# Masked search on VectorE, one operation behind each root, and Silu gates for two of four tiles

## What was changed

In the cross-attention the mask is no longer added by a matmul into the score bank. The scores are computed negated; one VectorE operation for each of the four 128-column groups adds the positive mask, writes the sum to SBUF and gives its minimum. The exponential then reads SBUF, in place, with scale -1; the probabilities have four buffers instead of three. A score bank waits for the search instead of the exponential.

In the feed-forward block, 127/max is prepared ahead of each root, and one operation behind the root gives the quantisation factor; the other factors are computed later (worth_x, worth_h). The square on ScalarE takes the factor in, the scaling of x2 moves to ScalarE (without the mean, which the next normalisation takes out), and so does the scaling of the second half of each hidden tile. The last two tiles use Silu on ScalarE and one product on VectorE. The order of the steps on every engine is written anew.

```diff
-        xmask = sb("xmask", [S, B, WIN], BF16)
+        xmask = sb("xmask", [R, B, WIN], BF16)
...
                     if k >= 2:
-                        pe.wait_ge(s_xexp, k - 1)
-                    mm(o[0:R, :], identd[:, :], xmask[:, b, :].unsqueeze(1).broadcast_to([S, 4, WIN]), start=True, stop=False)
+                        pe.wait_ge(s_xmax, k - 1)
                     for i in range(4):
-                        last = mm(..., ka[:, b, :], start=False, stop=(i == 3))
+                        last = mm(..., ka[:, b, :], start=True, stop=True)
...
                 def xmaxima(k):
                     v.wait_ge(s_xs, k + 1)
-                    if k >= 3:
-                        v.wait_ge(s_xexp, k - 2)
-                    nc.vector.tensor_reduce(xmax[:, k % 3, :], bank[4 + k % 2][0:R, :].rearrange("p (h k) -> p h k", h=4), AXX, ALU.max, negate=True).then_inc(s_xmax, 1)
+                    if k == 0:
+                        v.wait_ge(s_mask, 1)
+                    if k >= 4:
+                        v.wait_ge(s_xptp, k - 3)
+                    for i in range(4):
+                        last = nc.vector.tensor_tensor_reduce(xprob[:, k % 4, i, :], bank[4 + k % 2][0:R, i * WIN:(i + 1) * WIN], xmask[:, k // 2, :],
+                                                              1.0, -2.0 * NEG, ALU.add, ALU.min, accum_out=xmin[:, k % 4, i:i + 1])
+                    last.then_inc(s_xmax, 1)
...
                     for i in range(4):
-                        last = nc.scalar.activation(xprob[:, k % 3, i, :], bank[4 + k % 2][0:R, i * WIN:(i + 1) * WIN], ACT.Exp,
-                                                    bias=xmax[:, k % 3, i:i + 1], accum_out=xsum[:, k % 3, i:i + 1])
+                        last = nc.scalar.activation(xprob[:, k % 4, i, :], xprob[:, k % 4, i, :], ACT.Exp,
+                                                    bias=xmin[:, k % 4, i:i + 1], scale=-1.0, accum_out=xsum[:, k % 3, i:i + 1])
...
+                link(nc.vector.reciprocal(fs[:, t, 6:8], fs[:, t, 2:4]))
+                link(nc.vector.tensor_scalar(fs[:, t, 6:8], fs[:, t, 6:8], 127.0, None, ALU.mult))
 
             def quant_x(t):
+                f = fs[:, t, :]
+                v.wait_ge(s_rstd[1], t + 1)
+                link(nc.vector.scalar_tensor_tensor(f[:, 8:10], rstd[:, 1, t, 1:2].broadcast_to([R, 2]), 127.0 / 1e-4, f[:, 6:8], ALU.mult, ALU.min))
...
-                link(nc.vector.tensor_scalar(f[:, 4:6], f[:, 2:4], root, 1e-4, ALU.mult, ALU.max))
-                link(nc.vector.reciprocal(f[:, 6:8], f[:, 4:6]))
-                link(nc.vector.tensor_scalar(f[:, 8:10], f[:, 6:8], root, 127.0, ALU.mult, ALU.mult))
...
-                normal(1, t, res[:, t % 2, :], x2[:, t, :], s_x2)
...
+            def scale_x2(t):
+                act.wait_ge(s_rstd[1], t + 1)
+                nc.scalar.activation(x2[:, t, :], res[:, t % 2, :], ACT.Copy, scale=rstd[:, 1, t, 0:1]).then_inc(s_x2, 1)
+
+            def scale_h(k):
+                t = k // 2
+                act.wait_ge(s_qh, t + 1)
+                nc.scalar.activation(hg[:, t % 2, 1, 0:512], hg[:, t % 2, 1, 0:512], ACT.Copy, bias=MAGIC, scale=fs[:, t, 26:27]).then_inc(s_hq[1], 1)
...
+SILU = 4
...
-                nc.scalar.activation(th[...], bank[up_banks(k)[0]][0:R, :], ACT.Tanh, scale=fs[:, k // 2, 14:15]).then_inc(s_th, 1)
+                nc.scalar.activation(th[...], bank[up_banks(k)[0]][0:R, :], ACT.Silu if k >= SILU else ACT.Tanh, scale=fs[:, k // 2, 14:15]).then_inc(s_th, 1)
...
-                link(nc.vector.scalar_tensor_tensor(th[:, k % 2, :], th[:, k % 2, :], 1.0, u[0:R, :], ALU.add, ALU.mult))
+                if k < SILU:
+                    link(nc.vector.scalar_tensor_tensor(th[:, k % 2, :], th[:, k % 2, :], 1.0, u[0:R, :], ALU.add, ALU.mult))
                 nc.vector.tensor_tensor(hraw[:, t % 2, hf * 512:(hf + 1) * 512], th[:, k % 2, :], w[0:R, :], ALU.mult).then_inc(s_h, 1)
...
             def quant_h(t):
                 f = fs[:, t, :]
                 v.wait_ge(s_rr3, t + 1)
-                link(nc.vector.tensor_tensor(f[:, 23:24], f[:, 22:23], f[:, 15:16], ALU.mult))
-                link(nc.vector.tensor_scalar(f[:, 24:25], f[:, 18:19], f[:, 23:24], 1e-4, ALU.mult, ALU.max))
-                link(nc.vector.reciprocal(f[:, 25:26], f[:, 24:25]))
-                link(nc.vector.tensor_scalar(f[:, 26:27], f[:, 25:26], f[:, 23:24], 127.0, ALU.mult, ALU.mult))
+                nc.vector.scalar_tensor_tensor(f[:, 26:27], f[:, 22:23], f[:, 20:21], f[:, 25:26], ALU.mult, ALU.min).then_inc(s_qh, 1)
...
+            def worth_h(t):
+                f = fs[:, t, :]
+                link(nc.vector.tensor_tensor(f[:, 23:24], f[:, 22:23], f[:, 15:16], ALU.mult))
+                link(nc.vector.tensor_scalar(f[:, 24:25], f[:, 18:19], f[:, 23:24], 1e-4, ALU.mult, ALU.max))
+                link(nc.vector.scalar_tensor_tensor(f[:, 27:28], f[:, 24:25], 1.0 / 127.0, watan[0:R, 2:3], ALU.mult, ALU.mult))
```

More of the change, by code:

```diff
@@ L219, in decoder @@
         s_xq, s_xqp, s_take, s_x2 = (sem(n) for n in ("s_xq", "s_xqp", "s_take", "s_x2"))
-        s_f, s_uv, s_th, s_h, s_hg, s_hsq, s_ms, s_rr3, s_hq, s_hqp, s_y3, s_r3, s_yo = (sem(n) for n in (
-            "s_f", "s_uv", "s_th", "s_h", "s_hg", "s_hsq", "s_ms", "s_rr3", "s_hq", "s_hqp", "s_y3", "s_r3", "s_yo"))
+        s_f, s_fh, s_uv, s_th, s_h, s_hg, s_hsq, s_ms, s_rr3, s_qh, s_hqp, s_y3, s_r3, s_yo = (sem(n) for n in (
+            "s_f", "s_fh", "s_uv", "s_th", "s_h", "s_hg", "s_hsq", "s_ms", "s_rr3", "s_qh", "s_hqp", "s_y3", "s_r3", "s_yo"))
+        s_hq = [sem(f"s_hq{i}") for i in range(2)]
         s_out = [sem(f"s_out{i}") for i in range(2)]
@@ L587, in xturn @@
                     for i in range(4):
-                        last = turn(bank[0][:, i * R:(i + 1) * R], xprob[:, k % 3, i, :], ident[0:R, 0:R])
+                        last = turn(bank[0][:, i * R:(i + 1) * R], xprob[:, k % 4, i, :], ident[0:R, 0:R])
                     last.then_inc(s_xptp, 1)
@@ L606, in _ @@
                 query(15)
-                xturn(0)
+                xscores(3)
                 query(16)
-                xscores(3)
-                xturn(1)
                 xscores(4)
                 query(17)
+                xturn(0)
+                query(18)
+                xscores(5)
+                xturn(1)
+                xscores(6)
+                query(19)
                 xvalues(0)
-                query(18)
+                query(20)
+                query(21)
+                query(22)
+                xturn(2)
                 xvalues(1)
[L616 to L619, removed]
+                query(23)
                 xturn(3)
                 xvalues(2)
-                query(21)
-                xscores(6)
-                query(22)
+                xscores(7)
                 xvalues(3)
-                query(23)
                 xturn(4)
-                xscores(7)
+                xscores(8)
+                xvalues(4)
                 context_out(0, 0)
                 xturn(5)
+                xscores(9)
+                xscores(10)
+                xturn(6)
+                xvalues(5)
                 context_out(0, 1)
[L632 to L636, removed]
                 xturn(7)
                 xvalues(6)
-                turn_x(0)
-                xscores(10)
+                xscores(11)
                 xvalues(7)
-                up(0, 1)
+                xturn(8)
+                xscores(12)
                 pe.wait_ge(s_xres, 1)
@@ L645, in _ @@
                 context_out(1, 1)
+                turn_x(0)
+                xturn(9)
+                xvalues(8)
+                xscores(13)
+                xturn(10)
+                up(0, 1)
+                xvalues(9)
+                xturn(11)
+                xscores(14)
+                xvalues(10)
+                pe.wait_ge(s_take, 1)
+                turn_x(1)
+                xvalues(11)
                 pe.wait_ge(s_h, 1)
                 up(1, 1)
[L648 to L659, removed]
+                xscores(15)
+                pe.wait_ge(s_xres, 2)
+                context_out(2, 0)
+                xturn(12)
+                context_out(2, 1)
+                xturn(13)
                 pe.wait_ge(s_h, 2)
                 up(2, 2)
[L662 to L671, removed]
                 xvalues(12)
@@ L676, in _ @@
                 xvalues(14)
+                pe.wait_ge(s_h, 3)
+                up(3, 2)
                 pe.wait_ge(s_xo, B)
@@ L912, in gate, with silu_table @@
                     act.wait_ge(s_h, k - 1)
-                nc.scalar.activation(th[:, k % 2, :], bank[up_banks(k)[0]][0:R, :], ACT.Tanh, scale=fs[:, k // 2, 14:15]).then_inc(s_th, 1)
+                nc.scalar.activation(th[:, k % 2, :], bank[up_banks(k)[0]][0:R, :], ACT.Silu if k >= SILU else ACT.Tanh, scale=fs[:, k // 2, 14:15]).then_inc(s_th, 1)
+            def silu_table():
+                nc.scalar.activation(segm[:, :], mhalf[0:1, 0:1], ACT.Silu)
```

(162 more changed lines are left out.)

132 lines of the change are left out of this document (53 added, 79 removed).

## What the kernel has to compute

```python
scores = (q_nope . k_nope + q_rope . k_rope) * scale          # cross-attention
good = (k_ids <= qs) & (k_ids >= qs - LOOKBACK)               # LOOKBACK = 8
scores = where(good, scores, NEG)                             # NEG = -1e30
attn = softmax(scores, axis=-1)

def _act_quant(x):
    scale = 127.0 / clip(max(abs(x), axis=-1), 0.0001, None)
    y = clip(round(x * scale), -128, 127) / scale
...
def _linear_bit(x, w, g):
    xq = _act_quant(_rmsnorm(x, g))
    wq = _ternary_quant(w)
    return einsum('bsd,od->bso', xq, wq)
swish = silu(_linear_bit(x, w1, g1))
h = swish * _linear_bit(x, w2, g2)
return _linear_bit(h, w3, g3)
...
x = _layernorm(x + attn(x, ...)); x = _layernorm(x + xattn(x, ctx, ids, ...)); x = _layernorm(x + ffn(x, ...))
```

## Baseline

| | before |
|---|---|
| time, median of 3 runs | 168.52 us (166.96 to 168.87) |
| profiled execution: time, span | 167.5 us, 165.7 us |
| busy: TensorE, weight loads | 141.8 us (86%), 99.2 us (60%) |
| busy: VectorE | 117.9 us (71%) |
| busy: ScalarE | 97.0 us (59%) |
| busy: GpSimd | 70.3 us (42%) |
| mean granted TensorE clock | 0.945 |

### One profiled run, no edit

One profiled execution on the slowest core, in us unless ns is written; L12 is line 12 of the kernel. 1 busy time (PEld: TensorE's weight loads), 2 busy tenths in 40 slices (PEclk: granted clock), 3 DMA queues, 4 the chain that ended last, 5 costly groups with the idle time before them and its releaser, 6 DMA issues.

```text
span 165.7 us, 2877 instructions
## 1 busy us (share of the span) xinstructions
PE 141.8 (86%) x967; PEld 99.2 (60%) x967; DVE 117.9 (71%) x287; ACT 97.0 (59%) x269; POOL 70.3 (42%) x72
## 2 busy tenths in 40 slices
PE   7989989998889887998999999999899883946850
PEld 2447865474669665776776766775575552634730
DVE  4075470856758877658476497699999999899860
ACT  0365644473639524898996889559788414771210
POOL 8200980189012343343563555555457402563320
PEclk9999999999999999999999999999999999597555
DMA  4999999991000000000000000000000000000022
GB/s 147 375 360 296 395 343 289 393 327 41 6 2 0 0 0 4 0 0 0 0 4 0 0 2 2 6 0 0 0 0 0 4 0 0 0 2 2 0 61 63
DMA packets 5409, 12.94 MB, mean 78 GB/s; under 512 B 1661, under 2 KB 3294, under 8 KB 4750
## 3 DMA queue, kind: packets, MB, share of 16 engines
q1 hardware_dynamic: 5102, 12.19, 22.0%
q10 hardware_dynamic: 288, 0.52, 1.0%
HBM read 12.25 MB, written 0.46 MB: 77 GB/s over the span
## 4 chain that ended last, share of the span: by engine, by line
DVE 33%; PE 33%; ACT 16%; issue 10%; POOL 3%; DMA 2%; SPq 0%; DVEq 0%; POOLq 0%; ACTq 0%
PE banks L518 7%; ACT lower L942 6%; PE banks L308 4%; DVE xmax L1327 3%; PE banks L580 3%; PE banks L419 2%; PE banks L371 2%; PE banks L380 2%; ACT big L775 2%; DMA lower<-in_wqk 2%; ACT w_t L808 2%; PE banks L438 2%; DVE stage L1269 2%; POOL big L1586 2%; ACT lower L775 2%
## 5 line engine op out<-in xcount | busy, mean ns | idle before, releaser
L1611 POOL TENSOR_TENSOR lower<-lower,xrec 112x512 f32<-112x512 f32 x16 | 18.4, 1151 | 22.0 <-DVE xrec L1333 21.8
L775 ACT ACTIVATE lower<-banks 128x448 f32<-128x448 f32 (+3 forms) x38 | 18.7, 497 | 13.6 <-PE banks L371 3.8
L942 ACT ACTIVATE lower<-banks,xmax 112x128 f32<-112x128 f32 x64 | 22.6, 373 | 4.6 <-DVE xmax L1327 4.4
L1566 POOL TENSOR_TENSOR rstd<-veps,mhalf 112x1 f32<-112x1 f32 (+1 forms) x12 | 9.4, 781 | 31.4 <-DVE veps L1097 21.4
L580 PE MATMUL banks<-ka,big 128*112 128x128 f32 x128 | 18.0, 284 | 0.0
L580 PEld LDWEIGHTS banks<-ka,big 128*112 128x112 f32 x128 | 14.8, 176 | 3.6 <-issue 3.6
L308 PE MATMUL banks<-cst,lower 112*128 112x112 f32 (+1 forms) x104 | 15.2, 269 | 0.4 <-POOL lower L1611 0.4
L1586 POOL TENSOR_TENSOR big<-lower 64x448 f32<-64x448 f32 x8 | 11.0, 1380 | 10.2 <-DVE lower L1167 10.1
L518 PE MATMUL banks<-wvo,lower 128*112 128x256 f32 x64 | 15.0, 382 | 0.4 <-ACT lower L775 0.4
L900 ACT ACTIVATE stage<-banks 128x448 bf16<-128x448 f32 x12 | 6.5, 543 | 13.8 <-PE banks L308 13.8
L308 PEld LDWEIGHTS banks<-cst,lower 112*128 112x128 f32 (+1 forms) x104 | 11.4, 141 | 4.5 <-issue 2.7
(11 more groups left out here) (147 smaller groups left out, 307.6 us busy)
## 6 DMA issues: line engine op xcount, KB each, us to landing
stage<-in_w_o SPq DMA_DIRECT2D x1, 2048.0 KB, 14.7
stage<-in_w SPq DMA_DIRECT2D x2, 1024.0 KB, 18.7
stage<-in_w_ukuv SPq DMA_DIRECT2D x2, 512.0 KB, 7.4
kv_t<-in_kv_win SPq DMA_DIRECT2D x1, 1024.0 KB, 8.0
kv_n<-in_w SPq DMA_DIRECT2D x1, 1024.0 KB, 23.0
stage<-in_w_uq SPq DMA_DIRECT2D x1, 768.0 KB, 6.3
lower<-in_x_t ACTq DMA_DIRECT2D x2, 256.0 KB, 3.5
lower<-in_wqk SPq DMA_DIRECT2D x2, 256.0 KB, 4.2
```

The source lines that it names most:

```text
L775: return nc.scalar.activation(dst, src, ACT.Copy, scale=scale)
L942: last = nc.scalar.activation(xprob[:, k % 3, i, :], bank[4 + k % 2][0:R, i * WIN:(i + 1) * WIN], ACT.Exp, bias=xmax[:, k % 3, i:i + 1], a ...
L1566: g.tensor_tensor(rstd[:, n, t, 0:w], veps[:, n, t, 0:w], mhalf[:, 0:w], ALU.pow).then_inc(s_rstd[n], 1)
L1611: g.tensor_tensor(xprob[:, k % 3, :, :], xprob[:, k % 3, :, :], xrec[:, k % 3, :].unsqueeze(2).broadcast_to([R, 4, WIN]), ALU.mult).then_i ...
```

## Measured

Change in run time: -4.6%.

| | before | changed |
|---|---|---|
| time, median | 167.15 us (166.96 to 168.87) | 160.57 us (159.72 to 163.03) |
| ratio to before | | 0.954, 95% interval 0.948 to 0.960 |
| profiled execution: time, span | 167.5 us, 165.7 us | 162.9 us, 161.0 us |

The change made the kernel faster by 4.6% (forecast: 162 us, range 156 to 168). Two of the changed kernel's five executions were slow ones, 163.0 us and the profiled one of 162.9 us, and the ratio leaves them out. The profiled one is 2.3 us above the median because its first score matmul began late, at 67.67 us instead of 64.88; in three kernels of the experiments that differ from it only behind this point it began between 65.0 and 65.7 us.

A forecast was written before the change was run, and what follows sets the result against it. TensorE was taken as fullest from 60 to about 107 us, VectorE as carrying the chain of waits afterwards. From 168.5 us, minus 2 front gain, plus 2.5 search loss, minus 6.5 tail, gives 162 us, range 156 to 168.

The forecast's parts named there:

- After 107 us VectorE's list sets the time: From 107 us on, the chain of waits runs almost wholly on VectorE, busy 9.4 of 10 us between 145 and 155.
- The tail saves 6.5 us: After 107 us, VectorE loses gate operations, scalings and small operations behind roots; about 6.5 us net saved.
- the four gate products: In the tail, VectorE loses four gate operations of 674 ns, 2.7 us.
- the scalings of the hidden tiles and of x2: In the tail, VectorE loses four scalings of 548 ns (2.2 us) and four of about 0.4 us; 3.8 us.
- Three operations behind each root, 2 us net: In the tail, VectorE loses three small operations behind each of eight roots, some 4 us, of which half returns.
- The search costs 0.5 us more a unit, 8 us in all, 2.5 us of it lost after 107 us: Cross-attention: four operations of 0.3 us replace one reduction per unit, 8 us more over 16 units, 2.5 without VectorE room.
- Matmuls saved and latency added nearly balance, 2 us gain before 107 us: Before 107 us, dropping mask matmuls of 418 ns per unit nearly balances the search's added latency; 2 us gain.

## Afterwards

### Why the prediction was right, and where its steps were not

**The main cause.** From the first score matmul on, the profiled execution of the changed kernel is 7.5 us shorter (93.3 against 100.8), and two engines have a part in that. Of it, 4.3 us (42.6 to 38.3) lie ahead of VectorE's addition of the second output projection. There TensorE is busy nearly all the time at a granted clock of 1.00 (41.8 of 42.6 us before, 37.4 of 38.3 after). Without the mask matmuls, eleven of 0.42 us or 4.6 us in that stretch, it has less to do; what else was moved across the addition nearly cancels. ScalarE keeps up with it: it is busy 37.3 of 38.3 us there, against 36.2 of 42.6 before. This part comes from the mask search and the new order together, and neither brings it alone. The other 3.2 us (58.2 to 55.0) lie behind that addition, where VectorE's list sets the time and VectorE has 2.6 us less to do. This part comes from Silu in the last two tiles, which costs 2.1 us when it is undone (160.6 to 162.7), and from the eight scalings given to ScalarE, which cost 2.6 us when they are undone (160.6 to 163.2).

The two stretches in every kernel, in us of its profiled execution:

| kernel | first score matmul to second addition | from there to the end | VectorE busy in the latter |
|---|---|---|---|
| before | 42.6 | 58.2 | 49.8 |
| before, with the search alone | 46.8 | 59.8 | 50.1 |
| before, with Silu and scalings alone | 42.7 | 55.4 | 45.1 |
| changed | 38.3 | 55.0 | 47.2 |
| changed, tanh gates in all tiles | 38.3 | 57.1 | 49.2 |
| changed, eight scalings on VectorE | 38.5 | 57.8 | 49.5 |
| changed, preparation behind the roots | 38.3 | 54.5 | 47.0 |
| changed, mask by matmul, banks held | 65.4 | 53.6 | 45.5 |

What touches gates, scalings and factors leaves the first column as it was, within 0.3 us; only the search and the order move it.

**After 107 us VectorE's list sets the time: right.** In six of the eight kernels VectorE idles 7.5 to 8.4 us behind the second addition, so the length follows its work. The two that idle longer have waits of their own: 1.6 us for GpSimd's gain (0.2 before) and 1.7 for the last down matmuls (0.9 before) with Silu and the scalings alone, 1.5 us for a store of the output with the search alone. Those waits are why VectorE's 4.7 us less shortened that stretch by only 2.8 us when Silu and the scalings were put into the kernel before (165.1 us, ratio 0.986): what the parts are worth depends on the order.

**The tail saves 6.5 us: oversized.** The prediction took 2.7 us for the four gate products, and 2.1 came; it took 3.8 us for the scalings of the hidden tiles and of x2, and 2.6 came. The terms that it listed add up to 8.5 us (2.7, 2.2, 1.6 and half of 4), not to the 6.5 that it went on with. Behind the second addition 3.2 us were saved.

**Three operations behind each root, 2 us net: wrong.** With the reciprocal and the product with 127 put behind the roots again the kernel took 160.0 us, and the stretch behind the first addition 61.9 us against 62.4: no gain shows. The same operations are done at either place, and a list that is busy 54 of 62 us pays for an operation, not for its place. Nor are there fewer: behind the second addition the changed kernel does 56 small operations on factors in 13.9 us, where the kernel before did 54 in 12.4.

**The search costs 0.5 us more a unit, 8 us in all, 2.5 us of it lost after 107 us: oversized.** The four operations start 0.21 us apart and a unit takes 0.93 us against 0.69. With the search alone VectorE had 2.8 us more to do (81.1 against 78.4 from the first score matmul on). The estimate charged each operation its full length; the trace shows them overlapped. The 2.5 us loss is not there also because the new order leaves only three units to search behind the second addition (2.8 us), where five were left before (3.4 us).

**Matmuls saved and latency added nearly balance, 2 us gain before 107 us: wrong, and too small by half.** The second addition started at 107.5 us before, so its 4.3 us are the measure of this step. Nothing balances there: in the order before, the search lost time (46.8 instead of 42.6 us up to that addition), and in the new order the stretch shrank by almost all that TensorE was spared. The search alone made the kernel 5.0 us slower (173.4 us): TensorE stood waiting for queries and copies, and its granted clock was 0.50 from 82 to 86 us, where it had been 1.00. That is the lower of its two levels, 1.2 instead of 2.4 GHz. The new order with the mask matmul and banks held until the exponential took 186.7 us. The prediction counted the operations of the front and not the order that was rewritten with them. The clock fell at a wait of 1.1 us that ended at 79.4 us (0.50 from 80 us on) and was back at 1.00 at 87 us, after TensorE had worked without a gap; a wait of 1.5 us that ended at 70.9 us had left it at 1.00. The Trainium skill says in "TensorE: Matmul & The Clock Gate", section "What's actually happening", that the default state is the throttled one and that activity releases the throttle. The trace agrees in direction: down behind a wait, up behind unbroken work.

**Luck in the sum.** The forecast took 6 us off (2 less 2.5, and 6.5), and 7.5 came. The front gave 2.3 us more than was taken and the 2.5 us loss did not come, while the tail gave 3.3 us less. That 162 lies so near to 160.6 us is in part the cancelling of these three errors.

**What stays open.** The new order with everything else undone was not run, and the mask matmul and the held banks were only put back together. So how the 4.3 us of the front divide between the matmuls that are gone, the banks that come free early and the order is argued from TensorE's busy time and not shown by a run of its own.

### What to carry to other kernels

Put marks into both traces where the fullest engine changes, and compare length and that engine's work between them. With one mark at the first addition the whole gain here seemed VectorE's; the second mark shows that more than half was TensorE's. Taking operations off the full engine pays about what they last only as long as the list can close up; in an order with waits in it, nearly half was lost. Undo a part in the new order as well as adding it to the old one. The search without the new order was a loss of 5.0 us against the kernel before, the new order without the search a loss of 25 us against the changed kernel, and together they gain.

### What the runs showed of the hardware

A VectorE operation on 112 numbers can last as long as a GpSimd operation beside it. Timeline of the changed kernel:

```profile
138.60 1.27 POOL L1633 TENSOR_TENSOR stage<-stage,g_b 112x512 f32<-112x512 f32 x1 [0.88 <-PE banks L308]
138.62 1.25 DVE L1319 SCALAR_TENSOR_TENSOR fs<-fs 112x1 f32<-112x1 f32 x1
...
149.09 0.21 DVE L1319 SCALAR_TENSOR_TENSOR fs<-fs 112x1 f32<-112x1 f32 x1
```

The same line takes 1.25 us where GpSimd's gain runs from 138.60 to 139.87, and 0.21 us at 149.09, where GpSimd is idle. The long one lasts until GpSimd's end. The operands of the line are all in SBUF. The Trainium skill says in "SBUF — State Buffer", section "Who interferes with whom", that a "DVE instruction with two SBUF inputs contends with a GpSimd instruction that reads SBUF", and the rows agree. Such a stall adds to VectorE's busy time: of the four operations of one line of factors (L1278) two take 0.16 us and two 1.19 and 1.11, each of the long ones while GpSimd's gain runs.

The other thing not expected was that a fused add and minimum over 128 columns, 0.29 us long with a read-out of 0.08 us behind it, starts every 0.21 us.
